# A fused block of eight groups of sequences: x loaded ahead of weights, gate chunks in two items, softplus by Abs on ScalarE, B and C split in PSUM

### What does this kernel compute?

```python
gp = _leaky(jnp.einsum('th,ehm->etm', x, w_gate))
up = jnp.einsum('th,ehm->etm', x, w_up)
y_all = jnp.einsum('etm,emh->eth', gp * up, w_down)
...
x_dbl = jnp.einsum('bld,ed->ble', u_c, x_proj_w)
dt, Bt, Ct = jnp.split(x_dbl, [DT_RANK, DT_RANK + D_STATE], axis=-1)
delta = jax.nn.softplus(jnp.einsum('blr,dr->bld', dt, dt_proj_w) + dt_proj_b)
# step: h = exp(d_t * A) * h + d_t * B_t * u_t ; y = sum over the state of h * C_t
...
x = x + _L0_attn_ref(_L0_cond_ref(x, cond_64, ...), ...)
x = x + _L0_ffn_ref(_L0_cond2_ref(x, fside_16xSxS_0, mask_BxS_bk0, ...), ...)
```

### What was edited?

The x of the first three groups is loaded ahead of the weights, or of the last set-up part, and the gate weights have a semaphore that only TensorE's first gate product waits for. Each gate chunk `m0` to `m3` becomes two items: `m` (gate and up) and `w` (the router weight spread and multiplied in). Softplus becomes max(z, 0) + ln(1 + exp(-|z|)): ScalarE takes Abs out of PSUM where VectorE added the bias and clamped, and the bias enters the product as a ninth row against a row of ones. The remainders of the B and C rows stay in PSUM, where the first one was copied to SBUF. The wait for `eb` moves from the end of set-up to the first `acc-1`. `ORDER` is a new list throughout; set-up part `last` now stands behind the fifth state of the first scan. Beginning and set-up of the two lists, and the code:

```diff
-    set.mix mix.xT/0 mix.lgA/0 mix.router/0 mix.cwA/0 mix.m0/0 mix.m1/0 mix.m2/0 mix.m3/0 mix.m4/0 mix.moe/0 set.scan
-    mix.xy/0 mix.norm/0 mix.xT/1 mix.xnT/0 mix.lgA/1 mix.router/1 pre.u0/0 pre.u1/0 set.last pre.su0/0 pre.su1/0
-    pre.bc/0 pre.d/0 pre.sp/0 scan.rows/0 pre.du/0 mix.cwA/1 mix.m0/1 mix.m1/1 scan.skip/0 scan.b0/0 scan.a0/0
...
+    set.mix mix.xT/0 mix.lgA/0 mix.router/0 mix.cwA/0 mix.m0/0 mix.w0/0 mix.m1/0 mix.m2/0 mix.m3/0 mix.w1/0 mix.w2/0
+    mix.w3/0 mix.m4/0 mix.moe/0 mix.xy/0 set.scan mix.norm/0 mix.xT/1 mix.xnT/0 mix.lgA/1 mix.router/1 pre.u0/0
+    pre.u1/0 pre.su0/0 pre.su1/0 pre.bc/0 pre.d/0 pre.sp/0 pre.du/0 mix.cwA/1 mix.m0/1 scan.rows/0 scan.b0/0
...
+    scan.a4/0 scan.h4/0 scan.a5/0 mix.moe/1 mix.xy/1 scan.h5/0 mix.norm/1 scan.c4/0 set.last scan.r4/0 scan.a6/0
...
-            "bc": (dve_pre, "bc_r"), "d0": (dve_pre, "de0"), "d1": (dve_pre, "de1"),
+            "bc": (dve_pre, "bc_lo"), "d0": (dve_pre, "de0"), "d1": (dve_pre, "de1"),
...
+                (dtw_t[104:105].rearrange("p h m -> p (h m)"), row(A["L0_attn_dt_proj_b"])),
...
-                    for p in {"mix": ["mix"], "scan": ["scan", "last"], "last": []}[part]:
+                    if part == "mix":
+                        x_load(0)
+                    for p in {"mix": ["mix", "gate"], "scan": ["scan", "last"], "last": []}[part]:
+                        if p == "last":
+                            x_load(2)
                         for dst, src in loads[p]:
                             sp.dma_start(dst, src).then_inc(loaded[p], 16)
+                    if part == "mix":
+                        x_load(1)
...
-                    act.activation(bc3[0:64, g % 2, :], bc_r, copy).then_inc(*act_pre.done("bc_mid", g))
+                    act.activation(bc3[0:64, g % 2, :], out_of("bc")[0:64, :], copy).then_inc(*act_pre.done("bc_mid", g))
+                elif item == "d":
+                    for h in range(2):
+                        act.wait_ge(*pe_pre.at(f"d{h}", g))
+                        if g > 1:
+                            act.wait_ge(*act_scan.at(f"decay{NS - 1}_1", g - 2))
+                            act.wait_ge(*dve_pre.at("du", g - 2))
+                        act.activation(delta[:, g % 2, h, :], out_of(f"d{h}")[:], ACT.Abs).then_inc(*act_pre.done(f"ab{h}", g))
...
-                        act.activation(delta[:, g % 2, h, :], delta[:, g % 2, h, :], ACT.Exp).then_inc(*act_pre.done(f"e{h}", g))
+                        act.wait_ge(*act_pre.at(f"ab{h}", g))
+                        act.activation(delta[:, g % 2, h, :], delta[:, g % 2, h, :], ACT.Exp, scale=-1.0).then_inc(*act_pre.done(f"e{h}", g))
...
-                dve.wait_ge(*all_loaded(part))
+                if part != "mix":
+                    dve.wait_ge(*all_loaded(part))
...
-                    dve.tensor_tensor(bc_r, out_of("bc")[0:64, :], bc3[0:64, g % 2, :],
+                    dve.tensor_tensor(out_of("bc")[0:64, :], out_of("bc")[0:64, :], bc3[0:64, g % 2, :],
                                       ALU.subtract).then_inc(*dve_pre.done("bc_r", g))
                     dve.wait_ge(*act_pre.at("bc_mid", g))
-                    dve.tensor_tensor(bc3[0:32, g % 2, :], bc_dt[0:32, :], bc3[0:32, g % 2, :],
+                    dve.tensor_tensor(bc3[0:32, g % 2, :], out_of("bc")[0:32, :], bc3[0:32, g % 2, :],
                                       ALU.subtract).then_inc(*dve_pre.done("bc_lo", g))
-                elif item == "d":
-
-                    for h in range(2):
-                        dve.wait_ge(*pe_pre.at(f"d{h}", g))
-                        if g > 1:
-                            dve.wait_ge(*act_scan.at(f"decay{NS - 1}_1", g - 2))
-                        dve.tensor_scalar(delta[:, g % 2, h, :], out_of(f"d{h}")[:], dt_b[:, h:h + 1], CLAMP, ALU.add,
-                                          ALU.min).then_inc(*dve_pre.done(f"cl{h}", g))
                 elif item == "sp":
                     for h in range(2):
                         dve.wait_ge(*act_pre.at(f"sp{h}", g))
-                        dve.scalar_tensor_tensor(out=delta[:, g % 2, h, :], in0=out_of(f"d{h}")[:],
-                                                 scalar=dt_b[:, h:h + 1], in1=delta[:, g % 2, h, :], op0=ALU.add,
-                                                 op1=ALU.max).then_inc(*dve_pre.done(f"de{h}", g))
+                        dve.scalar_tensor_tensor(out=delta[:, g % 2, h, :], in0=out_of(f"d{h}")[:], scalar=0.0,
+                                                 in1=delta[:, g % 2, h, :], op0=ALU.max,
+                                                 op1=ALU.add).then_inc(*dve_pre.done(f"de{h}", g))
...
-                pe.wait_ge(*dve_set.at("eb"))
...
+                    if (g, k) == (0, 0):
+                        pe.wait_ge(*all_loaded("gate"))
...
-                        pe.matmul(o[:], dtw_t[96:104, h, :], dt_s, start=True, stop=True,
+                        pe.matmul(o[:], dtw_t[96:105, h, :], dt_s, start=True, stop=True,
```

More of the change, by code:

```diff
@@ L77 @@
[L77 to L131, removed]
@@ L142 @@
-    att.T3/3 scan.c15/4 scan.r15/4 mix.m2/6 ffn.fin/2 att.end/4 pre.r1/5 pre.du/5 att.W2/3 scan.b0/5 mix.m3/6 att.op/4
-    scan.a0/5 att.V3/3 scan.b1/5 scan.h0/5 scan.c0/5 scan.a1/5 att.W3/3 att.norm/4 scan.skip/5 scan.b2/5 att.xn2T/4
-    ffn.norm/3 mix.m4/6 scan.r0/5 att.q0/4 scan.h1/5 ffn.xfT/3 scan.b3/5 att.q1/4 scan.a2/5 scan.h2/5 att.q2/4
-    scan.a3/5 ffn.lgD/3 scan.c1/5 ffn.router/3 att.q3/4 mix.xT/7 att.q4/4 scan.r1/5 att.mask/4 att.q5/4 att.q6/4
-    att.q7/4 att.k/4 ffn.z15/3 scan.h3/5 scan.c2/5 scan.b4/5 mix.lgA/7 scan.r2/5 att.v/4 scan.a4/5 scan.b5/5 att.S0/4
@@ L157 @@
-    att.V2/4 ffn.fin/3 att.T3/4 att.end/5 scan.a0/6 pre.du/6 scan.skip/6 att.W2/4 att.op/5 scan.b0/6 att.mask/5
-    att.V3/4 scan.b1/6 att.norm/5 att.W3/4 att.xn2T/5 ffn.norm/4 mix.m2/7 scan.c0/6 pre.r0/6 scan.h0/6 ffn.xfT/4
-    att.q0/5 scan.r0/6 mix.m3/7 scan.a1/6 att.q1/5 scan.c1/6 ffn.lgD/4 att.q2/5 scan.h1/6 att.q3/5 ffn.router/4
-    att.q4/5 scan.b2/6 att.q5/5 scan.r1/6 scan.a2/6 att.q6/5 att.q7/5 pre.r1/6 att.k/5 scan.b3/6 att.v/5 ffn.z15/4
-    scan.h2/6 scan.a3/6 scan.b4/6 scan.c2/6 scan.r2/6 att.S0/5 ffn.cwD/4 mix.m4/7 scan.b5/6 scan.c3/6 att.P0/5
@@ L167 @@
-    scan.h9/6 scan.a10/6 scan.c9/6 scan.b11/6 scan.r9/6 scan.b12/6 att.V1/5 scan.h10/6 pre.u0/7 scan.c10/6 scan.r10/6
-    pre.u1/7 scan.a11/6 scan.c11/6 scan.h11/6 scan.b13/6 scan.r11/6 ffn.e11/4 scan.b14/6 scan.a12/6 scan.c12/6
-    pre.su0/7 scan.h12/6 pre.su1/7 att.N3/5 scan.a13/6 att.T2/5 scan.r12/6 scan.h13/6 scan.c13/6 scan.b15/6 scan.a14/6
-    scan.r13/6 att.W1/5 scan.h14/6 pre.bc/7 scan.a15/6 att.V2/5 scan.c14/6 scan.r14/6 ffn.e12/4 pre.d/7 scan.c15/6
-    scan.h15/6 ffn.e13/4 scan.r15/6 pre.sp/7 scan.a0/7 scan.rows/7 ffn.e14/4 att.T3/5 ffn.acc14/4 pre.du/7 att.end/6
@@ L172 @@
-    ffn.fin/4 scan.b0/7 scan.b1/7 scan.skip/7 scan.h0/7 att.op/6 scan.c0/7 att.W2/5 scan.b2/7 att.V3/5 att.norm/6
-    scan.a1/7 scan.r0/7 scan.h1/7 att.W3/5 att.xn2T/6 att.q0/6 att.q1/6 ffn.norm/5 scan.a2/7 att.q2/6 scan.b3/7
-    att.q3/6 scan.c1/7 ffn.xfT/5 scan.r1/7 scan.h2/7 att.q4/6 ffn.lgD/5 scan.c2/7 ffn.router/5 scan.r2/7 scan.a3/7
-    scan.b4/7 scan.h3/7 att.q5/6 pre.r0/7 att.q6/6 att.q7/6 att.mask/6 att.k/6 scan.c3/7 pre.r1/7 scan.r3/7 att.v/6
-    scan.a4/7 att.S0/6 scan.b5/7 scan.h4/7 ffn.cwD/5 scan.c4/7 scan.b6/7 scan.r4/7 ffn.z15/5 att.P0/6 scan.a5/7
@@ L182 @@
-    scan.h11/7 ffn.e11/5 ffn.e12/5 scan.b13/7 att.P3/6 scan.r11/7 scan.b14/7 ffn.e13/5 scan.a12/7 att.N3/6 ffn.e14/5
-    scan.h12/7 scan.c12/7 scan.a13/7 scan.r12/7 ffn.acc14/5 att.T2/6 att.W1/6 scan.h13/7 scan.c13/7 scan.b15/7
-    scan.a14/7 att.V2/6 scan.r13/7 scan.c14/7 scan.h14/7 scan.r14/7 scan.a15/7 att.T3/6 scan.c15/7 scan.h15/7 att.W2/6
-    att.V3/6 scan.r15/7 ffn.fin/5 att.end/7 att.W3/6 ffn.norm/6 att.op/7 ffn.xfT/6 att.norm/7 ffn.lgD/6 ffn.z15/6
-    att.xn2T/7 att.q0/7 att.q1/7 att.q2/7 ffn.router/6 att.mask/7 att.q3/7 att.q4/7 att.q5/7 att.q6/7 att.q7/7 att.k/7
@@ new lines @@
+    scan.a1/0 scan.h1/0 scan.b3/0 scan.c1/0 scan.r1/0 scan.a2/0 mix.w2/1 scan.h2/0 pre.r0/0 scan.c2/0 scan.b4/0
+    mix.m3/1 scan.r2/0 mix.m4/1 mix.w3/1 scan.a3/0 scan.b5/0 scan.c3/0 mix.xT/2 scan.h3/0 scan.r3/0 scan.b6/0
+    scan.a4/0 scan.h4/0 scan.a5/0 mix.moe/1 mix.xy/1 scan.h5/0 mix.norm/1 scan.c4/0 set.last scan.r4/0 scan.a6/0
+    mix.lgA/2 mix.router/2 scan.b7/0 mix.xnT/1 scan.c5/0 scan.r5/0 pre.r1/0 scan.b8/0 scan.h6/0 scan.a7/0 pre.u0/1
+    scan.c6/0 scan.r6/0 pre.su0/1 scan.h7/0 pre.u1/1 scan.b9/0 scan.c7/0 scan.r7/0 scan.a8/0 scan.b10/0 scan.h8/0
@@ new lines @@
+    scan.c8/0 scan.a9/0 scan.r8/0 pre.su1/1 scan.b11/0 pre.r0/1 scan.h9/0 scan.c9/0 scan.r9/0 scan.b12/0 scan.a10/0
+    mix.cwA/2 scan.h10/0 mix.m0/2 scan.c10/0 scan.a11/0 mix.w0/2 scan.r10/0 pre.bc/1 scan.b13/0 pre.r1/1 scan.c11/0
+    scan.h11/0 mix.m1/2 mix.m2/2 scan.a12/0 scan.r11/0 scan.h12/0 scan.a13/0 scan.c12/0 scan.b14/0 mix.w1/2 scan.r12/0
```

(67 more changed lines are left out.)

147 lines of the change are left out of this document (83 added, 64 removed).

### What does the profiler show before the change?

One profiled execution on the slowest core, in us unless ns is written; L12 is line 12 of the kernel. 1 busy time (PEld: TensorE's weight loads), 2 busy tenths in 40 slices (PEclk: granted clock), 3 DMA queues, 4 the chain that ended last, 5 costly groups with the idle time before them and its releaser, 6 DMA issues. The chain is left out here.

```text
span 1111.2 us, 17815 instructions
## 1 busy us (share of the span) xinstructions
PE 942.8 (85%) x5420; PEld 598.7 (54%) x5420; DVE 903.9 (81%) x2457; ACT 723.9 (65%) x1961; POOL 732.6 (66%) x318
## 2 busy tenths in 40 slices
...
DMA packets 64133, 77.34 MB, mean 70 GB/s; under 512 B 13574, under 2 KB 31918, under 8 KB 64038
## 3 DMA queue, kind: packets, MB, share of 16 engines
...
## 5 line engine op out<-in xcount | busy, mean ns | idle before, releaser
L667 POOL TENSOR_TENSOR y_sum<-y_sum,chain 128x1024 f32<-128x1024 f32 x128 | 301.8, 2358 | 135.4 <-DVE chain L1140 126.1
L657 POOL TENSOR_TENSOR chain<-du,b_wide 128x1024 f32<-128x1024 f32 x128 | 305.5, 2398 | 43.6 <-DVE du L1122 37.2
L1134 DVE TENSOR_TENSOR_SCAN chain<-decay,chain 128x512 f32<-128x512 f32 x256 | 297.4, 1203 | 14.3 <-POOL chain L657 12.0
L828 ACT ACTIVATE decay<-delta,a_neg 128x508 f32<-128x508 f32 x256 | 168.4, 682 | 62.8 <-DVE chain L1134 56.0
L882 ACT ACTIVATE sc<-sc,neg_max 128x129 f32<-128x129 f32 x512 | 197.7, 390 | 7.4 <-DVE neg_max L1171 7.4
L673 POOL TENSOR_TENSOR sc<-sc,den 128x2048 f32<-128x2048 f32 x32 | 115.5, 3612 | 89.1 <-DVE den L1178 89.1
L1444 PEld LDWEIGHTS ffn_sum<-f_w,fh 128*128 128x128 f32 x960 | 125.9, 195 | 73.1 <-issue 41.6
L1140 DVE TENSOR_TENSOR chain<-chain,c_wide 128x1024 f32<-128x1024 f32 x128 | 155.2, 1213 | 5.9 <-PE c_wide L1365 4.3
L1171 DVE CUSTOM_DVE_ANT_0 sc<-work,bias,s_null 128x128 f32<-128x128 f32 x512 | 141.2, 346 | 15.2 <-PE work L1410 15.0
L1444 PE MATMUL ffn_sum<-f_w,fh 128*128 128x128 f32 x960 | 131.6, 281 | 9.1 <-DVE fh L1200 8.8
L1284 PE MATMUL work<-xf_t,f_w 128*128 128x512 f32 x240 | 127.1, 614 | 6.5 <-DVE neg_max L1171 4.4
...
## 6 DMA issues: line engine op xcount, KB each, us to landing
b_wide<-b_dram SPq DMA_DIRECT2D x128, 256.0 KB, 3.3
cw_wide<-cw_dram SPq DMA_DIRECT2D x120, 256.0 KB, 3.6
...
```

The source lines that it names most:

```text
L657: pool.tensor_tensor(slot.rearrange("p (h t) -> p h t", h=2), du[:], b_wide[:, k % 4, :].unsqueeze(1).to_broadcast([P, 2, T]), ALU.mult).t ...
L667: pool.tensor_tensor(y_sum[:], y_sum[:], chain_slot(s, g), ALU.add).then_inc(*pool_scan.done(f"y{s}", g))
L828: act.activation(decay[h][:].rearrange("p (b l) -> p b l", b=GB)[:, :, 1:], delta[:, g % 2, h, :].rearrange("p (b l) -> p b l", b=GB)[:, : ...
L1134: dve.tensor_tensor_scan(half, decay[h][:], half, 0.0, ALU.mult, ALU.add).then_inc(*dve_scan.done(f"state{s}_{h}", g))
```

### How long did it take before?

| | |
|---|---|
| time, median of 3 runs | 1112.86 us (1111.03 to 1116.72) |
| the profiled execution | 1112.93 us, span 1111.2 us |
| mean granted TensorE clock | 0.949 |
| busy: TensorE, VectorE | 942.8 us (85%), 903.9 us (81%) |
| busy: GpSimd, ScalarE | 732.6 us (66%), 723.9 us (65%) |

### What did the forecast say?

VectorE and TensorE were both taken as busy 277 of 300 us in the middle, and TensorE as the bound at the end. Sum: 1112.9 - 18 (start) - 6 (middle) = 1089 us, range 1072 to 1106.

### Faster or slower?

Run time went down by 3.0%.

| | before | after |
|---|---|---|
| time, median | 1113.96 us (1111.03 to 1116.72) | 1079.85 us (1079.82 to 1082.18) |
| ratio | | 0.9699, 95% interval 0.9670 to 0.9729 |
| span of the profiled execution | 1111.2 us | 1080.3 us |
| mean granted TensorE clock | 0.949 | 0.946 |

The account below looks back on a forecast made before the run.

Parts of the forecast that it names:

- the start: Before the first scan: loading x first and moving the last set-up part into the running scan would save 18 us.
- the middle: Groups of scans: VectorE relieved by a net 12 us, half counted since TensorE is as full, so 6 us saved.
- the set-up part that moved into the running scan: In the start: moving it removes about 9.8 us between second router and 67.4 us; about 5 us falls inside the scan.
- Both of VectorE's waits ahead of the router sums: In the start: waits of 4.92 and 7.68 us, put down to x sent behind weights, would go with x first.
- what VectorE was relieved of: In the middle: clamp and slower last split go, about 5 us of set-up comes in; net 12 us, half counted.
- the last split of B and C: In the middle on VectorE: 1459 ns from SBUF should fall to about 0.7 us from PSUM, saving another 6 us.
- the clamp: In the middle: VectorE loses 16 clamps of 730 ns, or 11.3 us.
- the share that counts: In the middle: half of VectorE's net 12 us was counted, because TensorE is as full and its work unchanged.
- The new order: Rival: reordered queues make TensorE wait in the middle, losing 10 us per 300 us, giving 1119 us; slower 0.07.
- The end: Last part, bound by TensorE at 51 of 61 us: left as it is, no gain counted.
- Abs on ScalarE: In the middle: the 16 Abs go to ScalarE, which has 82 us free in the same 300 us.

### Why was the prediction right in its time and wrong in its sum?

The forecast was 1089 us, 1072 to 1106, faster with a chance of 0.85; measured were 1079.85 us against 1113.96, a ratio of 0.9699. The direction and the range held, but the terms for the start and the middle were both wrong and their errors cancelled in part, so that the time fell into the range is in part luck.

The main cause of the gain is the new order of the items. In the seven groups between the end of the first group's scan and the end of the last one's, the changed kernel takes 790.7 us and the kernel before 818.8. All the new code under the old order takes 818.9 us there and 1108.4 us in all; the new order with the old softplus (bias and clamp on VectorE) and the old split of B and C takes 798.0 us there and 1087.4 us in all. So the order brings 20.8 us, and the code 7.3 us more, but only on top of that order.

- The start was to give 18 us, of which the set-up part that moved into the running scan was some 10. The scan did start 16.7 us earlier (84.2 to 67.5 us), as forecast. The step that failed is that this is carried to the end: the first group then took 90.8 us in place of 80.6, since that part now ran between its scans, and 6.5 us were left when it ended. With that set-up part alone put back, the first scan started at 78.1 us and the time was 1079.9 us, the same. What holds is the earlier loads: with all the new code under the old order, the set-up part ahead of the scan again, the first group ended 5.9 us earlier, and that is all that this kernel gained. What x alone gave of it was not run.
- Both of VectorE's waits ahead of the router sums were put down to x, sent behind weights. The second was that, through TensorE, which waited 6.56 us for x; it fell from 7.68 to 1.60 us. The first was not: it stayed at 4.92 us, as VectorE waits there for TensorE's products. It ended 4.5 us earlier, mostly because TensorE's first product no longer waits for the gate weights' loads and starts at 4.97 us, where it was 8.36.
- The middle was to give 6 us, half of what VectorE was relieved of. The sizes of that relief were right: the last split of B and C went from 1459 to 679 ns, the 11.3 us of the clamp went, and VectorE's busy time fell by 19.9 us. The step that failed is the share that counts: under the old order it was none (15.2 us less work in a middle of 818.9 against 818.8 us), under the new order 7.3 us.
- The new order was named only as the way in which the kernel could become slower, by 10 us in each 300. It worked the other way, by 20.8 of the 818.8 us: that is the mis-sized term, and it had no term of its own in the sum.
- The end was left as it is, and became 3.7 us longer (127.6 to 131.3 us) in an execution that was 2.3 us slower than the other three; in two other kernels with the new order it took 129.2 and 129.6 us.
- Abs on ScalarE cost nothing that shows: 16 times 596 ns, and ScalarE's busy time rose by 5.3 us in all. Under the new order the first scan started at 67.5 us with it and at 67.6 with the old softplus.

How an order can be worth 28 us (818.9 to 790.7, the same code under the old and the new one) though the work of VectorE, ScalarE and GpSimd changes by at most 4 us, and TensorE's by 10: each engine takes its instructions in the list's order, so one that waits holds back all that stands behind it. These are windows of that same middle, for the new order with the set-up part put back, then with only GpSimd and the DMA queue walking the old order, then with only the items of the first gated experts and of the scan's preparation (`mix` and `pre`) at their old places; the columns are us and the busy us of TensorE, its weight loads, VectorE, ScalarE and GpSimd, then clock, DMA share and GB/s.

```profile
160.30:949.80 789.50, 721.19 (x4355) 468.57 (x4355) 721.89 (x1968) 600.59 (x1670) 635.96 (x258) 0.98 0.24 72
```

```profile
160.00:1011.40 851.40, 735.07 (x4355) 477.52 (x4355) 724.73 (x1968) 602.19 (x1670) 635.49 (x258) 0.95 0.22 66
```

```profile
168.00:1106.90 938.90, 768.31 (x4361) 495.69 (x4359) 744.12 (x1970) 616.01 (x1681) 637.41 (x258) 0.92 0.19 60
```

GpSimd's work is the same within 2 us and VectorE's within 23, while the stretch grows by 62 and 149 us. TensorE's busy time grows too, by 14 and 47 us for the same products, at a mean granted clock of 0.95 and 0.92 where it was 0.98. The Trainium skill, "PSUM — Partial Sum Buffer", section "Engine vs sequencer instructions", says that the queues of ScalarE, VectorE and GpSimd are strictly first in, first out; these runs agree, as on VectorE and GpSimd the time goes into waits and not into work. One such wait, GpSimd's before it adds a state's output, for VectorE's product with C, summed over 160 to 940 us of the kernel before, and then of the changed one:

```profile
POOL y_sum L667 <- DVE chain L1140: 118.6, 39, 11.6
```

```profile
POOL y_sum L681 <- DVE chain L1158: 90.7, 30, 8.4
```

It is shorter by 27.9 us; with the new code under the old order it was 117.4 us. Taken over the middle of each kernel instead, it is 119.4 us before, 90.7 after, 118.2 with the new code under the old order and 94.1 with the old softplus and split under the new one. So it goes with the order. But GpSimd's work is the same in all four within 5 us, so its idle time has to shrink with the middle whatever the cause, and whether this wait causes the gain or only shows it was not tried.

What in the order makes the gain stays open. The split of the gate chunks into two items is not it by itself: added to the old order it made the kernel 16.6 us slower (1125.0 against 1108.4 us), and undoing it in the new one cost 12.9 us, where moving 28 items three places ahead with the split kept cost 24.2 us. That the orders hold only as a whole fits these runs and is not shown: the place of the set-up part made no difference, while three mixtures of the two orders, with 1125.0, 1143.5 and 1236.3 us, were slower than either. Products also take the four PSUM banks in the order of the list, and what the banks have in the gain, apart from the queues, was not tried.
